# Two contraction chunks side by side in each feed-forward weight block

### Which function is being tuned?

```python
def ternary_quant(w_fp32, g=64):
    w = w_fp32.astype(jnp.bfloat16)
    w_g = w.reshape(-1, g)
    scale = jnp.clip(jnp.mean(jnp.abs(w_g), axis=-1, keepdims=True), 1e-08, None)
    q = jnp.clip(jnp.round(w_g / scale), -1, 1)
    w_hat = (q * scale).reshape(w.shape)
    return w + jax.lax.stop_gradient(w_hat - w)
...
gu = jnp.einsum('bsd,hd->bsh', x, ternary_quant(w_gate_up))   # (16384, 2048)
gate, up = jnp.split(gu, 2, axis=-1)
hn = rms_norm(jax.nn.silu(gate) * up)
return jnp.einsum('bsh,dh->bsd', hn, ternary_quant(w_proj))   # (2048, 8192)
```

### Which lines change?

The host packs the weight blocks so that chunks 2j and 2j+1 lie element by element next to each other: position (pair, column, which of the two) instead of (chunk, column). The reduce reads the block in pairs and sums over both axes; a matmul's weights are every second element of a pair. There is one scale tile in place of two, written with each value twice; ScalarE's magnitudes are doubled, so that the same tile serves as threshold and as multiplier (which makes the magnitude comparison `2|w| > scale` in place of `|w| > scale/2`; the value that is kept is the scale times the comparison's 0 or 1, as before).

```diff
-    w1b = ins["w_gate_up"].reshape(2, 4, 128, 16, 128, 16)
-    w1b = np.ascontiguousarray(w1b.transpose(1, 3, 0, 4, 5, 2)).reshape(NB1, 128, 2048)
+    w1b = ins["w_gate_up"].reshape(2, 4, 128, 16, 128, 8, 2)
+    w1b = np.ascontiguousarray(w1b.transpose(1, 3, 0, 4, 5, 2, 6)).reshape(NB1, 128, 2048)
...
-    gsc = [M.sb("Q", f"gsc{i}", [128, 128], BF16) for i in (0, 1)]
-    ghf = [M.sb("Q", f"ghf{i}", [128, 128], BF16) for i in (0, 1)]
+    gsc = [M.sb("Q", f"gsc{i}", [128, 256], BF16) for i in (0, 1)]
...
-    def cview(t):
-        return t[:].rearrange("p (c n) -> p c n", n=128)
-
-    def over_chunks(t):
-        return t[:].unsqueeze(1).broadcast_to([128, 16, 128])
+    def pairs(t):
+        return t[:].rearrange("p (c n) -> p c n", n=256)
+
+    def chunk(t, c):
+        return t[:].rearrange("p (c n k) -> p c n k", n=128, k=2)[:, c // 2, :, c % 2]
+
+    def over_pairs(t):
+        return t[:].unsqueeze(1).broadcast_to([128, 8, 256])
...
-                        mm = t_.matmul(bank(b, tc), cview(qslot[b % NA])[:, c, :],
+                        mm = t_.matmul(bank(b, tc), chunk(qslot[b % NA], c),
...
-        s_.activation(out=qslot[i % NA][:], in_=wslot[i % NW][:], func=AF.Abs).then_inc(S["gab"])
+        s_.activation(out=qslot[i % NA][:], in_=wslot[i % NW][:], func=AF.Abs, scale=2.0).then_inc(S["gab"])
...
-        v.reduce_sum(part[i % 2][:].unsqueeze(2), wslot[i % NW][:].rearrange("p (c n) -> p n c", n=128),
-                     axis=AX.X, apply_absolute_value=True).then_inc(S["grd"])
+        v.reduce_sum(part[i % 2][:].unsqueeze(2).unsqueeze(3),
+                     wslot[i % NW][:].rearrange("p (c n k) -> p n c k", n=128, k=2), axis=AX.XY, apply_absolute_value=True).then_inc(S["grd"])
...
-        v.tensor_scalar(hf[:], pgs[:], 1.0 / 128, QEPS / 2, ALU.mult, ALU.max).then_inc(S["gs"])
-        v.tensor_scalar(sc_[:], pgs[:], 1.0 / 64, QEPS, ALU.mult, ALU.max).then_inc(S["gs"])
+        v.tensor_scalar(sc_[:].rearrange("p (n k) -> p n k", k=2),
+                        pgs[:].unsqueeze(2).broadcast_to([128, 128, 2]),
+                        1.0 / 64, QEPS, ALU.mult, ALU.max).then_inc(S["gs"])
...
-        v.tensor_tensor(cview(qb), cview(qb), over_chunks(hf), ALU.is_gt).then_inc(S["gm"])
+        v.tensor_tensor(pairs(qb), pairs(qb), over_pairs(sc_), ALU.is_gt).then_inc(S["gm"])
-        v.tensor_tensor(cview(qb), cview(qb), over_chunks(sc_), ALU.mult).then_inc(S["gm"])
+        v.tensor_tensor(pairs(qb), pairs(qb), over_pairs(sc_), ALU.mult).then_inc(S["gm"])
```

More of the change, by code:

```diff
@@ L58, in host_inputs @@
     bo_fm = np.ascontiguousarray(ins["bo"][PERM].reshape(DC, 128).T)
-    w1b = ins["w_gate_up"].reshape(2, 4, 128, 16, 128, 16)
-    w1b = np.ascontiguousarray(w1b.transpose(1, 3, 0, 4, 5, 2)).reshape(NB1, 128, 2048)
-    w2b = ins["w_proj"].reshape(128, 16, 4, 128, 16)
-    w2b = np.ascontiguousarray(w2b.transpose(1, 2, 3, 4, 0)).reshape(64, 128, 2048)
+    w1b = ins["w_gate_up"].reshape(2, 4, 128, 16, 128, 8, 2)
+    w1b = np.ascontiguousarray(w1b.transpose(1, 3, 0, 4, 5, 2, 6)).reshape(NB1, 128, 2048)
+    w2b = ins["w_proj"].reshape(128, 16, 4, 128, 8, 2)
+    w2b = np.ascontiguousarray(w2b.transpose(1, 2, 3, 4, 0, 5)).reshape(64, 128, 2048)
     wq = np.ascontiguousarray(ins["Wq"][PERM, :])
@@ L557, in tensor_prog @@
                         h0 = (16 * qr + c) * OWN + tc * 512
-                        mm = t_.matmul(bank(b, tc), cview(qslot[b % NA])[:, c, :], hn[:, h0:h0 + 512],
+                        mm = t_.matmul(bank(b, tc), chunk(qslot[b % NA], c), hn[:, h0:h0 + 512],
                                        start=(qr == 0 and c == 0), stop=(qr == 3 and c == 15))
@@ L567, in group_sum @@
         if i:
-            t_.wait_ge(S["gs"], 2 * i)
+            t_.wait_ge(S["gs"], i)
         t_.matmul(pgs[:], bd4[:], part[i % 2][:], start=True, stop=True).then_inc(S["gsm"])
@@ L903, in group_abs @@
             v.wait_ge(S["gsm"], i - 1)
-        v.reduce_sum(part[i % 2][:].unsqueeze(2), wslot[i % NW][:].rearrange("p (c n) -> p n c", n=128),
-                     axis=AX.X, apply_absolute_value=True).then_inc(S["grd"])
+        v.reduce_sum(part[i % 2][:].unsqueeze(2).unsqueeze(3),
+                     wslot[i % NW][:].rearrange("p (c n k) -> p n c k", n=128, k=2), axis=AX.XY, apply_absolute_value=True).then_inc(S["grd"])
     def quantize(v, i):
-        w, qb, sc_, hf = wslot[i % NW], qslot[i % NA], gsc[i % 2], ghf[i % 2]
+        w, qb, sc_ = wslot[i % NW], qslot[i % NA], gsc[i % 2]
         v.wait_ge(S["gsm"], i + 1)
         if i >= 2:
-            v.wait_ge(S["gq"], i - 1)
-        v.tensor_scalar(hf[:], pgs[:], 1.0 / 128, QEPS / 2, ALU.mult, ALU.max).then_inc(S["gs"])
-        v.tensor_scalar(sc_[:], pgs[:], 1.0 / 64, QEPS, ALU.mult, ALU.max).then_inc(S["gs"])
+            v.wait_ge(S["gm"], 2 * (i - 1))
+        v.tensor_scalar(sc_[:].rearrange("p (n k) -> p n k", k=2),
+                        pgs[:].unsqueeze(2).broadcast_to([128, 128, 2]),
+                        1.0 / 64, QEPS, ALU.mult, ALU.max).then_inc(S["gs"])
         v.wait_ge(S["gab"], i + 1)
-        v.wait_ge(S["gs"], 2 * i + 1)
-        v.tensor_tensor(cview(qb), cview(qb), over_chunks(hf), ALU.is_gt).then_inc(S["gm"])
-        v.wait_ge(S["gs"], 2 * i + 2)
+        v.wait_ge(S["gs"], i + 1)
+        v.tensor_tensor(pairs(qb), pairs(qb), over_pairs(sc_), ALU.is_gt).then_inc(S["gm"])
         v.wait_ge(S["gm"], 2 * i + 1)
-        v.tensor_tensor(cview(qb), cview(qb), over_chunks(sc_), ALU.mult).then_inc(S["gm"])
+        v.tensor_tensor(pairs(qb), pairs(qb), over_pairs(sc_), ALU.mult).then_inc(S["gm"])
         v.wait_ge(S["gsg"], i + 1)
```

### Where does the old version spend its time?

How to read it: one execution, slowest core, us unless ns; L and a number is a source line. 1 busy time by engine, 2 the same in 40 slices (tenths; PEclk the granted TensorE clock), 3 DMA queues, 4 the chain that set the end, 5 groups by cost and what they waited for, 6 DMA issues and landing times.

```text
span 4466.3 us, 36597 instructions; the slowest of 8 cores (4412.2 to 4466.3 us)
## 1 busy us (share of the span) xinstructions
PE 2953.5 (66%) x11976; PEld 1205.3 (27%) x11976; DVE 2540.8 (57%) x2260; ACT 2066.9 (46%) x1557; POOL 184.6 (4%) x294
## 2 busy tenths in 40 slices
PE   2544455266555566666665455588888889899888
PEld 1222122122111111111111221244444444444444
DVE  0111111033555555555554023699999999999997
ACT  3344433522445455666565112355555555554443
POOL 0000000010000000000000011000000000000000
PEclk9666666588666677787777687899999999999999
DMA  4111110254000000000000476433333333344443
GB/s 106 47 43 61 52 52 19 75 57 67 0 0 0 0 19 0 0 0 0 0 0 19 84 81 96 74 66 62 62 66 62 63 66 62 63 93 90 97 92 66
DMA packets 155323, 219.73 MB, mean 49 GB/s; under 512 B 105089, under 2 KB 113666, under 8 KB 148738
## 3 DMA queue, kind: packets, MB, share of 16 engines
q0 software_dynamic: 137760, 180.37, 23.4%
q1 hardware_dynamic: 17378, 37.01, 2.4%
HBM read 330.61 MB, written 16.78 MB: 78 GB/s over the span
## 4 chain that ended last, share of the span: by engine, by line
DVE 40%; PE 26%; ACT 17%; issue 11%; DMA 4%; DVEq 1%; ACTq 0%; POOL 0%; SPq 0%; POOLq 0%
DVE part L904 15%; DVE u L804 5%; DVE qslot L920 5%; DVE qslot L917 5%; ACT u L664 5%; PE pq L453 4%; ACT p4b L669 4%; PE pq L396 3%; PE pf4t L409 3%; PE pq L513 3%; PE pq L433 3%; DVE dsb L825 2%; PE pf5t L484 2%; DVE hn L879 2%; PE pf4t L478 2%
## 5 line engine op out<-in xcount | busy, mean ns | idle before, releaser
L547 PE MATMUL pq<-ln2x,qslot 128*128 128x512 bf16 x4096 | 910.0, 381 | 0.0
L904 DVE TENSOR_REDUCE part<-wslot 128x128 f32<-128x2048 bf16 x192 | 700.6, 3649 | 0.0
L735 ACT ACTIVATE wslot<-wslot 128x2048 bf16<-128x2048 bf16 x192 | 366.8, 1910 | 678.7 <-DVE part L904 678.4
L664 ACT ACTIVATE u<-u,abias_sb 128x2048 f32<-128x2048 f32 x192 | 383.2, 1996 | 388.3 <-DVE u L804 387.8
L547 PEld LDWEIGHTS pq<-ln2x,qslot 128*128 128x128 bf16 x4096 | 401.8, 98 | 473.1 <-issue 7.3
L558 PE MATMUL pq<-hn,qslot 128*128 128x512 bf16 x2048 | 468.3, 389 | 0.0
L453 PE MATMUL pq<-qfm,kfm 128*128 128x512 bf16 x768 | 279.2, 502 | 256.9 <-DVE u L804 223.3
L732 ACT ACTIVATE qslot<-wslot 128x2048 bf16<-128x2048 bf16 x192 | 365.8, 1905 | 148.2 <-PE pq L547 63.4
L804 DVE SCALAR_TENSOR_TENSOR u<-dqbb,pq 128x2048 f32<-128x2048 f32 x128 | 292.6, 2286 | 186.1 <-PE pq L453 186.1
L669 ACT ACTIVATE p4b<-u 128x2048 bf16<-128x2048 f32 x192 | 366.7, 1910 | 28.3 <-ACT u L664 0.4
L478 PE MATMUL pf4t<-p4b,vtm 128*128 128x512 bf16 x768 | 244.2, 449 | 146.1 <-DVE p4b L817 145.8
(11 more groups left out here) (114 smaller groups left out, 2803.1 us busy)
## 6 DMA issues: line engine op xcount, KB each, us to landing
wslot<-w POOLq DMA_DIRECT2D x192, 512.0 KB, 5.1
xt<-x_all POOLq DMA_DIRECT2D x32, 1024.0 KB, 5.8
wob<-wo POOLq DMA_DIRECT2D x32, 512.0 KB, 8.2
xoq<-x_own POOLq DMA_DIRECT2D x8, 1024.0 KB, 5.1
wqh<-wq POOLq DMA_DIRECT2D x16, 512.0 KB, 6.6
xw<-x_own POOLq DMA_DIRECT2D x8, 1024.0 KB, 5.1
x1s<-x SPq DMA_DIRECT2D x16, 512.0 KB, 3.6
x1l<-x1s SPq DMA_DIRECT2D x16, 512.0 KB, 6.8
```

The lines of the kernel that those rows point to most:

```text
L547: mm = t_.matmul(bank(b, tc), cview(qslot[b % NA])[:, c, :], ln2x[:, c * OWN + tc * 512:c * OWN + tc * 512 + 512], start=(c == 0), stop=(c ...
L664: s_.activation(out=u4[n % 2][:], in_=u4[n % 2][:], func=AF.Tanh, scale=CS, bias=abias[:, h * NBB + b:h * NBB + b + 1]).then_inc(S["th"])
L735: s_.activation(out=wslot[i % NW][:], in_=wslot[i % NW][:], func=AF.Sign).then_inc(S["gsg"])
L904: v.reduce_sum(part[i % 2][:].unsqueeze(2), wslot[i % NW][:].rearrange("p (c n) -> p n c", n=128), axis=AX.X, apply_absolute_value=True).t ...
```

### How long did it take before?

| | before |
|---|---|
| timed, median of 3 (lowest, highest) | 4525.43 us (4429.8, 4562.28) |
| profiled execution: time, span | 4467.85 us, 4466.3 us |
| TensorE matmul busy | 2953.5 us (66%) |
| TensorE weight load busy | 1205.3 us (27%) |
| VectorE busy | 2540.8 us (57%) |
| ScalarE busy | 2066.9 us (46%) |
| from 3300 to 3700 us: TensorE, VectorE, ScalarE busy of 400 us | 355.44, 390.05, 225.47 us |
| from 3300 to 3700 us: granted TensorE clock | 1.00 |

### What happened to the run time?

The kernel now needs 4.6% less time.

| | before | after |
|---|---|---|
| timed, median of 4 (lowest, highest) | 4477.81 us (4429.8, 4562.28) | 4289.72 us (4222.57, 4506.36) |
| ratio of comparable runs | | 0.9538, 95% interval 0.9497 to 0.9579 |
| profiled execution: time, span | 4467.85 us, 4466.3 us | 4227.77 us, 4226.2 us |
| TensorE matmul, VectorE, ScalarE busy | 2953.5, 2540.8, 2066.9 us | 2879.1, 2288.9, 2077.2 us |
| first and last matmul of the 128 blocks of w_gate_up (line 547, after: 550) start, same core | 2859.7, 3927.6 us | 2819.3, 3760.4 us |

The kernel is 4.6% faster. Both medians contain executions in which the cores of one die had a lower granted clock, and the ratio leaves those out. The feed-forward stage lost 200 us on core 2 (1607 to 1407). On core 4 it lost as much: its span fell from 4412.5 to 4225.0 us, while its stage started later (2805.0 and 2818.1 us), so 1607.5 became 1406.9 us.

What follows compares the result with a forecast made beforehand. VectorE sets the feed-forward pace at 8.36 us a block, with TensorE's floor at 7.35. Saving 0.7 to 1.0 us over 192 blocks gives 135 to 200 us; 190 off gives 4285 us, 8 times in 10 between 4215 and 4395.

Steps and rivals of the forecast that it cites:

- the same floor: Feed-forward blocks: TensorE by itself would need 14.7 us a pair, 7.35 a block, square sums included.
- a reduce that lifts half the penalty: VectorE's feed-forward reduce: 2.9 to 3.0 us, VectorE's pair 15.3 us, a block 0.7 us shorter.
- one that lifts all of it: VectorE's feed-forward reduce: 2.3 us, VectorE's pair 14.0 us, a block 1.0 us shorter, TensorE becoming the limit.
- The fear that skipping every other weight slows TensorE: Feed-forward weight loads: were a matmul to take 0.3 us, a block takes 9.7 us, kernel 4720; slower given 0.05.
- the scale writes: VectorE in each feed-forward block: one write fewer, the other twice as wide, taken as nil.

### Why was the prediction right?

- **What made the kernel faster is the order in which the reduce reads.** With elements 256 bytes apart VectorE's reduce of 2048 elements took 3650 ns; with neighbours read in pairs it takes 2279 ns. With the neighbours read apart again in the changed kernel it took 3666 ns and the ratio to before was 1.014 in place of 0.954; with the old layout read from end to end it took 2279 ns and the ratio was 0.954. Of the rest of the change, one scale tile by itself gave a ratio of 1.003, and the new layout serves only to let the sums over chunks be read in pairs. The Trainium skill, page "Advanced Engine Details and Errata", section "SBUF Cachelines", puts the line at 16 bytes and says that at least two hits on a line are needed to absorb the access latency. This case agrees: with two neighbours read together the reduce costs what elements in a row cost (2279 and 2279 ns), with every element read alone it costs 1.37 us more per 2048. That the line has 16 bytes no run here shows.

- **The pace before was VectorE's, and the pace after is TensorE's.** The prediction read 16.72 us for a pair of blocks from the starts of the reduce, and 14.7 from TensorE's own starts (twice 7.13, and 0.43 for the square sums). After the change the pair takes 14.69 us, and TensorE is busy 400.00 us of 400 where it was 355.44. Half of the difference, 1.015 us a block, times 192 is 195 us; the stage lost 200 us on core 2 and on core 4. The other 5 us come of the last 64 blocks, those of w_proj, to which the prediction gave the same floor: they have no square sums, TensorE's block there is 7.13 us and not 7.35, and they gave 1.14 us each where the first 128 gave 0.99. Taking another 1.33 us a block off VectorE, by leaving out its multiply, did not move the time (4221 us, beside 4223 and 4228 for the changed kernel): what the reduce saves beyond TensorE's pace brings nothing. The reduce gave 1.37 us a block, 263 us in all, of which the kernel got about 200.

- **The prediction weighed a reduce that lifts half the penalty** (2.9 to 3.0 us, 135 us in all) against one that lifts all of it (2.3 us, 200 us). The second came true, and so the saving is at the top of its range of 135 to 200 us. The 2.3 us had been taken from an instruction of another kind (float32, read from PSUM, 2286 ns); that the reduce would have the same rate was a guess, and with the old layout read from end to end it did, at 2279 ns.

- **The fear that skipping every other weight slows TensorE was unfounded.** A weight load took 98 ns in a row and 98 ns at every other element, and 32 matmuls took 7.07 us in both. (The 7.07 us contain the end of the last matmul, 0.38 us long, so the starts lie 0.216 us apart and not 0.221 as the prediction had it; its argument doesn't need the difference.) The Trainium skill, page "TensorE: Matmul & The Clock Gate", section "Weight-path perf modes — Fast Weight Load (FWL) and DoubleRow", has the fast load for packed or strided columns alike, with column steps from -1,023 to 1,024 elements. By that rule a step of 2 keeps the fast load, and the unchanged 98 ns agree.

- **One term was taken as nil and isn't: the scale writes.** The prediction left them out of its sum. One wide write keeps VectorE 0.52 us from its start to the compare, where two narrow ones took 0.39, so the change added 0.13 us a block to VectorE. With the reduce's penalty put back the pair was 0.31 us longer than before, 17.03 against 16.72, and 0.26 of that is the two wide writes. In the changed kernel this is hidden, since VectorE has room: its pair is about 14.3 us (6.52 us from one reduce to the gate product, 3400.93 to 3407.45, twice, and two halves of a gate product of about 0.65) against TensorE's 14.69. The prediction had 14.0.

- **The saving was foreseen; that the time came within 5 us was luck.** The forecast took 190 us off and said 4285 us, with a range of 4215 to 4395; the median is 4289.72 us. Its starting point, 4475 us, is no measured time but one chosen between the 4430 and the 4562 of the kernel before. The changed kernel's four times are 4222.57, 4227.77, 4351.66 and 4506.36 us, and the median is the mean of the middle two, near neither. The ratio of 0.9538 is 205 us of the 4430 that the kernel before takes (186 to 223 by the interval), and the stage's 200 us lie within that.

### What carries over to other kernels?

Where an engine reads across rows, look at its time per element beside an instruction that reads in a row: 3650 against 2286 ns for as many elements said that 1.36 us were there to be had, and putting two neighbours together in the host's layout got all of it. Before counting such a saving, work out the pace of the next engine from the starts of its own instructions; here it cut 263 us to 200. And look at what stands between a write and its reader: here a second small write filled that wait and was free, so removing it gained nothing, while making the one write wider cost 0.13 us a block.

### What had not been expected

- Dropping the second scale write, 0.28 us of VectorE's busy time in each block of a stage where VectorE sets the pace, gained nothing (ratio 1.0027, 0.9996 to 1.0057). Write to compare was 0.39 us with it and without it: a 0.28 us write and about 0.11 us until its reader may start. With the write 0.41 us long it was 0.52.
- The reduce's price of spreading hardly depended on how far, for the two distances that were run: 3650 ns with elements 256 bytes apart, 3666 with 512.
